# Two attentions of a four-stage block: the shift rows are issued from ScalarE's queue, and the first attention's scores become pairs

**Profiler page.** How to read it: one execution, slowest core, us unless ns; L and a number is a source line. 1 busy time by engine, 2 the same in 40 slices (tenths; PEclk the granted TensorE clock), 3 DMA queues, 4 the chain that set the end, 5 groups by cost and what they waited for, 6 DMA issues and landing times. The chain is left out here.

```text
span 3039.3 us, 52698 instructions
## 1 busy us (share of the span) xinstructions
PE 2416.7 (80%) x15697; PEld 957.9 (32%) x15768; DVE 2127.4 (70%) x4149; ACT 1694.7 (56%) x2466; POOL 1346.6 (44%) x1219
## 2 busy tenths in 40 slices
PE   3899999998996116999955888898988851499998
PEld 0222222222221113444423333333333210255554
DVE  3777778787782696888855666666656517688886
ACT  1577777776775356878832444444444320366665
POOL 6656667566621224555522224233232220366664
PEclk9899999999998558999977999898999975799999
DMA  3345455454432311222133333434433324212121
GB/s 117 108 135 147 144 151 140 141 157 133 136 114 75 119 56 53 62 66 67 54 101 81 111 115 108 120 109 120 121 105 111 95 75 173 67 63 62 62 62 49
DMA packets 271805, 310.23 MB, mean 102 GB/s; under 512 B 39664, under 2 KB 182704, under 8 KB 270384
## 3 DMA queue, kind: packets, MB, share of 16 engines
q1 hardware_dynamic: 271664, 308.59, 34.0%
HBM read 195.70 MB, written 95.42 MB: 96 GB/s over the span
## 5 line engine op out<-in xcount | busy, mean ns | idle before, releaser
L588 DVE TENSOR_REDUCE a_mx<-a_ps_m 128x2 f32<-128x1024 f32 x512 | 620.8, 1223 | 205.2 <-PE a_ps_m L416 203.7
L506 ACT ACTIVATE a_pt<-a_ps_s 128x512 f32<-128x512 f32 x1024 | 556.6, 598 | 234.0 <-PE a_ps_s L430 231.3
L2236 DVE CUSTOM_DVE_ANT_0 c_ps_m<-c_ps_m,c_hide 128x256 f32<-128x256 f32 x1024 | 403.3, 457 | 289.7 <-PE c_ps_m L2036 277.8
L2139 ACT ACTIVATE c_pt<-c_ps_s 128x1024 f32<-128x1024 f32 x256 | 262.0, 1023 | 376.6 <-PE c_ps_s L2053 376.2
L430 PE MATMUL a_ps_s<-a_qst,a_kst 49*128 49x512 f16 x1024 | 268.6, 398 | 64.8 <-DMA a_qst<-a_shift 46.3
L440 PE MATMUL a_ps_o<-a_pt,a_vt 128*32 128x512 f32 x2048 | 280.4, 620 | 0.9 <-ACT a_od L492 0.6
L416 PE MATMUL a_ps_m<-a_kst,a_qst 48*128 48x512 f16 x1024 | 239.3, 398 | 8.3 <-DVE a_mx L588 8.2
L1662 POOL TENSOR_TENSOR fint_it<-fint_g,fint_v 128x512 f32<-128x512 f32 x128 | 163.1, 1274 | 141.2 <-ACT fint_g L1503 106.6
L1282 POOL TENSOR_TENSOR fmx_it<-fmx_it,fmx_inv 128x2560 f32<-128x2560 f32 (+2 forms) x35 | 144.8, 4136 | 174.6 <-DVE fmx_inv L1220 174.6
L430 PEld LDWEIGHTS a_ps_s<-a_qst,a_kst 49*128 49x128 f16 x1024 | 72.5, 93 | 428.7 <-ACT a_pt L506 347.5
L2332 POOL TENSOR_TENSOR c_ob<-c_ob,c_rb 128x1024 f32<-128x1024 f32 x16 | 37.7, 2353 | 350.3 <-DMA c_rb<-c_recip 332.2
(11 more groups left out here) (220 smaller groups left out, 4891.6 us busy)
## 6 DMA issues: line engine op xcount, KB each, us to landing
a_values<-a_od SPq DMA_DIRECT2D x64, 256.0 KB, 2.6
c_values<-c_od SPq DMA_DIRECT2D x64, 256.0 KB, 2.2
a_qst<-a_stack_q SPq DMA_DIRECT2D x192, 64.0 KB, 2.8
a_kst<-a_stack_k SPq DMA_DIRECT2D x192, 64.0 KB, 2.8
c_qst<-c_stack_q SPq DMA_DIRECT2D x192, 64.0 KB, 2.3
a_x_t<-x SPq DMA_DIRECT2D x16, 512.0 KB, 5.7
a_c_t<-ctx SPq DMA_DIRECT2D x16, 512.0 KB, 4.5
a_swp_q<-a_raw_q SPq DMA_DIRECT2D x64, 128.0 KB, 2.1
```

The source lines that it names most:

```text
L506: nc.scalar.activation(pt[k % 2][:, 2 * pr + e, :], ps_s[e][:], ACT.Exp, scale=SCALE).then_inc(s["ex"], 1)
L588: nc.vector.reduce_max(mx[:, qc, c, :, j % PR], ps_m[r % 2][:], axis=AX.X).then_inc(s["red"], 1)
L2139: nc.scalar.activation(pt[t % 2][:], ps_s[:].rearrange("p e (r n) -> p (e r) n", n=S), ACT.Exp, scale=SCALE).then_inc(s["ex"], 1)
L2236: last = nc.vector.tensor_tensor_reduce(at, at, hide[par][:, qc, :], 1.0, HIDE, ALU.add, ALU.max, mx[:, qc, c, e, j % PR:j % PR + 1])
```

**Old kernel.**

| | before |
|---|---|
| time, median of 3 runs | 3041.09 us (3036.71 to 3041.77) |
| the profiled execution: time, span | 3041.12 us, 3039.3 us |
| busy: PE, DVE, ACT, POOL | 2416.7, 2127.4, 1694.7, 1346.6 us |
| first attention: first score matmul to last exponential's start | 97.0 to 964.9 us |
| second attention: the same | 1646.0 to 2474.0 us |
| first attention's exponentials (1,024 of 128x512) | 556.6 us busy |
| granted TensorE clock in windows from 120 to 860 us | 0.95 to 0.98 |
| granted TensorE clock in windows from 1700 to 2200 us | 0.91 to 0.93 |

**Computes.**

```python
x = x + tanh(g_xattn[0]) * L0_xattn(layernorm(x), ctx, ctx)   # 16 heads of 16 features, 512 x 512 scores, rotary
x = x + tanh(g_ffn[0])   * L0_ffn(layernorm(x))
x = x + tanh(g_xattn[1]) * L1_xattn(layernorm(x), ctx, masks) # 32 heads in 8 groups, 256 x 256 scores
x = x + tanh(g_ffn[1])   * L1_ffn(layernorm(x))
# in each attention:
scores = einsum('bdhn,bdhm->bhnm', q, k) / sqrt(HD)
prob   = softmax(scores)
out    = W @ einsum(prob, v) + bias
```

**Modification.** The two transfers of a shift row are issued by ScalarE, on its own DMA queue, after it has waited for its own copy; `shift_row` leaves SyncE's order. In the first attention the copy for the next batch's first half moves from slot 28 to 26, with the item "s" from 27 to 25, and the second half of "v", the first part of "m" and their VectorE evictions move accordingly. SyncE's order is changed in the place of the context load, of `stack(b + 2, 0)` and of some writes. The first attention's two score tiles become one PSUM tensor `ps_s`, which one exponential of 128x1024 reads; TensorE waits for that whole exponential before the next pair. In the second attention GpSimd's `split_k` goes ahead of `normalise`.

```diff
@@ attention_over_features
-             ("k", 2, 1, (15, 17)), ("v", 1, 0, (19,)), ("v", 1, 1, (21,)), ("m", -1, 0, (23, 25)),
-             ("s", 1, 0, (27,)), ("m", -1, 1, (29, 31))]
+             ("k", 2, 1, (15, 17)), ("v", 1, 0, (19,)), ("m", -1, 0, (21, 23)), ("s", 1, 0, (25,)),
+             ("v", 1, 1, (27,)), ("m", -1, 1, (29, 31))]
...
-        ps_s = [m.ps(f"ps_s{e}", [P, N], F32) for e in range(2)]
+        ps_s = m.ps("ps_s", [P, 2, N], F32)
...
-            def shift_row(b, c, par):
-
-                sp.wait_ge(s["s_free"], 2 * b + c + 1)
-                settle()
-                until(sp, "p2", 2 * SLOTS * (b - 2) + (c + 1) * SLOTS)
-                settle()
-                for e in range(2):
-                    sp.dma_start(qst[par][64 * e + ROWS:64 * e + ROWS + 1, PR * c:PR * c + PR],
-                                 shift[c][PR * e:PR * e + PR, :]).then_inc(s[f"shiftrow{c}"], 16)
...
                 if has(b):
                     values_out(b, 0)
-                    shift_row(b, 1, par)
...
                 if has(b + 1) and not first:
                     stack(b + 1, 1, 1 - par)
+                if has(b + 3) and not (fixed(b) and b == -3):
+                    load_context(b + 3)
                 if has(b):
                     values_out(b, 1)
                 if has(b + 2):
                     swap(b + 2, "k", 1)
+                    stack(b + 2, 0, par)
                     write(b + 2, "q", 1)
-                    stack(b + 2, 0, par)
-                if has(b + 3) and not (fixed(b) and b == -3):
-                    load_context(b + 3)
+                if has(b):
+                    values_out(b, 2)
                 if has(b + 2):
                     write(b + 2, "k", 1)
-                if has(b):
-                    values_out(b, 2)
-                if has(b + 1):
-                    shift_row(b + 1, 0, 1 - par)
...
+                until(pe, "ex", SLOTS * b + t)
                 for e in range(2):
-                    until(pe, "ex", 2 * SLOTS * b + 2 * t + e - 1)
                     at = slice(64 * e, 64 * e + ROWS + 1)
-                    nc.tensor.matmul(ps_s[e][:], kst[par][at, j, P * mc:P * mc + P], qst[par][at, j, :],
-                                     start=True, stop=True).then_inc(s["p2"], 1)
+                    last = nc.tensor.matmul(ps_s[:, e, :], kst[par][at, j, P * mc:P * mc + P], qst[par][at, j, :],
+                                            start=True, stop=True)
+                last.then_inc(s["p2"], 1)
...
-            def shift_copy(b, c):
+            def shift_copy(b, c, par):
                 act.wait_ge(s["s_ready"], 2 * b + c + 1)
                 until(act, f"shiftrow{c}", 32 * b)
                 nc.scalar.activation(shift[c][:], ps_x[0:2 * PR, :], ACT.Copy, scale=-1.0).then_inc(s["s_free"], 1)
+                act.wait_ge(s["s_free"], 2 * b + c + 1)
+                nc.scalar.nop().then_inc(s["settled"], 1)
+                for e in range(2):
+                    act.dma_start(qst[par][64 * e + ROWS:64 * e + ROWS + 1, PR * c:PR * c + PR],
+                                  shift[c][PR * e:PR * e + PR, :]).then_inc(s[f"shiftrow{c}"], 16)
...
+                act.wait_ge(s["p2"], SLOTS * b + t + 1)
                 if pr == 0:
                     until(act, "pv", GROUPS * b + k - 1)
-                for e in range(2):
-                    act.wait_ge(s["p2"], 2 * SLOTS * b + 2 * t + e + 1)
-                    nc.scalar.activation(pt[k % 2][:, 2 * pr + e, :], ps_s[e][:], ACT.Exp,
-                                         scale=SCALE).then_inc(s["ex"], 1)
+                nc.scalar.activation(pt[k % 2][:, 2 * pr:2 * pr + 2, :], ps_s[:], ACT.Exp,
+                                     scale=SCALE).then_inc(s["ex"], 1)
...
-                    if t == 28 and has(b + 1):
-                        shift_copy(b + 1, 0)
+                    if t == 26 and has(b + 1):
+                        shift_copy(b + 1, 0, 1 - par)
...
-                    if t in (19, 21) and has(b + 1):
-                        keep_v(b + 1, (t - 19) // 2, 1 - par)
-                    if t == 25 and has(b - 1):
+                    if t in (19, 27) and has(b + 1):
+                        keep_v(b + 1, (t - 19) // 8, 1 - par)
+                    if t == 23 and has(b - 1):
                         add_residual(b - 1, 0)
@@ attention_over_tokens: shift_row leaves SyncE, shift_copy issues, as above
...
                 if has(b + 1) and not first:
                     stack(b + 1, 1, 1 - par)
+                if has(b + 3) and not (fixed(b) and b == -3):
+                    load_context(b + 3)
...
                 if has(b + 2):
                     stack(b + 2, 0, par)
-                    write_q(b + 2, 1)
                 if has(b):
                     values_out(b, 2)
-                if has(b + 1):
-                    shift_row(b + 1, 0, 1 - par)
-                if has(b + 3) and not (fixed(b) and b == -3):
-                    load_context(b + 3)
+                if has(b + 2):
+                    write_q(b + 2, 1)
...
@@ GpSimd
+                if has(b + 2):
+                    split_k(b + 2)
                 if has(b - 1):
                     normalise(b - 1)
                     bias_residual(b - 1)
                 if has(b + 2):
-                    split_k(b + 2)
                     split_q(b + 2, 0)
```

More of the change, by code:

```diff
@@ L230, in stack @@
                 settle()
-                until(sp, "p2", 2 * SLOTS * (b - 2) + (c + 1) * SLOTS)
+                until(sp, "p2", SLOTS * (b - 2) + (c + 1) * SLOTS // 2)
                 settle()
@@ L426, in scores @@
                     pe.wait_ge(s[f"shiftrow{j // PR}"], 32 * (b + 1))
+                until(pe, "ex", SLOTS * b + t)
                 for e in range(2):
-                    until(pe, "ex", 2 * SLOTS * b + 2 * t + e - 1)
                     at = slice(64 * e, 64 * e + ROWS + 1)
-                    nc.tensor.matmul(ps_s[e][:], kst[par][at, j, P * mc:P * mc + P], qst[par][at, j, :],
-                                     start=True, stop=True).then_inc(s["p2"], 1)
+                    last = nc.tensor.matmul(ps_s[:, e, :], kst[par][at, j, P * mc:P * mc + P], qst[par][at, j, :],
+                                            start=True, stop=True)
+                last.then_inc(s["p2"], 1)
             def values(b, k, par):
                 g, mc = k // NCH, k % NCH
-                pe.wait_ge(s["ex"], 2 * SLOTS * b + 4 * k + 4)
+                pe.wait_ge(s["ex"], SLOTS * b + 2 * k + 2)
                 if mc == 0:
@@ L521, in step @@
                     if t == 10 and has(b):
-                        shift_copy(b, 1)
+                        shift_copy(b, 1, par)
                     if t == 13 and has(b + 2):
@@ L1873, in stack @@
                         sp.dma_start(qst[par][at, PR * c:PR * c + PR, :], qs).then_inc(s[f"stack{c}"], 16)
[L1875 to L1881, removed]
             def values_out(b, q):
```

**Forecast.** The prediction took TensorE to set the pace in both attentions, waiting for the shift row at batch starts because of queue order. Sum: 3041 - 134 - 48 + 45 + 22 + 15 = 2941 us, range 2875 to 3005.

**Outcome.** Faster: a run takes 3.9% less time than it did.

The changed kernel takes 2918.51 us (median of 4 runs, 2914.76 to 2931.97), the kernel before 3039.24 us beside it. The ratio is 0.9611, with a 95% interval of 0.9577 to 0.9644: 121 us less, where 100 us were forecast. The profiled execution took 2921.22 us, its span is 2919.4 us.

The account below looks back on a forecast made before the run.

Parts of the forecast that it names:

- The wait for the shift rows would go: Both attentions: nearly all of TensorE's wait at batch starts, 46.3 + 87.6 = 134 us, was expected to go.
- The clock behind each wait would come back: TensorE's matmuls behind each wait, slowed by its clock cost: 1.5 us for each of 32 batches, about 48 us saved.
- ScalarE's two issues would cost the first attention 45 us: First attention: ScalarE stands in TensorE's loop, so its copy wait and two issues are charged whole, 32 x 1.4 us.
- The issues would cost the second attention 22 us: Second attention: ScalarE has slack, so only half the cost of its waiting and issuing is charged, 22 us.
- Pairs cost nothing: Score pairs: the wider exponential takes 1.023 against 1.09 us, but TensorE waits for the whole pair; counted as zero.
- The reordering would give back 15 us: Reordered stacks and context: 15 us charged, since a removed wait tends to reappear as one on stacks or VectorE.

**Why the prediction was right, and where steps of it missed.**

The main cause of the 121 us is that the shift rows are no longer issued behind other transfers that SyncE sends and waits for in one fixed order. In the second attention one batch's rows had lain 10.3 us between their copy and their issue, and TensorE had waited 87.6 us in all; after the change it waits 0.3 us. Moving one statement of SyncE's order in the kernel before, with nothing sent elsewhere, cut that wait to 14.3 us and the time to 2981.85 us, beside 3025.72 us for the kernel before. So the cause of the wait is the place in the order, and neither a slow transfer nor the want of another queue. It is not the whole gain: with the issue alone moved to ScalarE the kernel gained 64 us, and the changed order of the other work gave about 55 more.

Point by point:

- **The wait for the shift rows would go, 134 us.** Right: 46.3 and 87.6 us fell to nothing that is listed and 0.3 us.
- **The clock behind each wait would come back, estimated at 48 us, half of it in each attention.** Half of it is shown. In the kernel before, the granted clock after one wait of 4.08 us was 0.51 from 427 to 433 us, about the lower of its two levels (1.2 GHz), and 1.00, the higher (2.4 GHz), from 433 to 440. In the second attention the 5,770 matmuls took 27 us less (717.0 to 689.7), with the granted clock at 0.99 in place of 0.92. In the first the changed kernel shows hardly any: its clock was 0.97 in place of 0.96, and without the pairs, which change how busy time is recorded, it was 0.96 and the matmuls took 817.1 us against 805.9 before. With pairs undone and SyncE issuing early they took 790.4 us there, at 0.99.
- **ScalarE's two issues would cost the first attention 45 us.** Right in size. With SyncE issuing instead, that attention took 817.6 in place of 860.0 us, 42 us less; without pairs 817.6 in place of 866.9, 49 us. This is where the first attention's gain went: with SyncE issuing early it was 50 us shorter than before (868 to 818), with ScalarE issuing 8. The make-up is less sure: the prediction charged ScalarE's time alone, but without pairs 27 of the 49 us are matmuls that took longer at a lower clock (817.1 against 790.4 us), so a part of the match may be luck. On the whole kernel SyncE's issue was worth 29 us, and 37 without pairs.
- **The issues would cost the second attention 22 us.** Wrong as far as the runs resolve: with SyncE issuing, that attention took 737 and 740 us, no less than the 730 and 731 with ScalarE. ScalarE is busy 367 of 731 us there, which leaves room for the delay.
- **Pairs cost nothing.** Right within what the runs resolve: 2918.51 against 2916.98 us with ScalarE issuing, 2889.59 against 2879.56 with SyncE, and 817.6 us for the first attention in both forms of the latter.
- **The reordering would give back 15 us, as waits on stacks or VectorE.** The size was near and the cause wrong. In the second attention 87.3 us of waiting went and TensorE's idle time fell by 69.7, so 17.6 us came back. As far as the listed waits show it, they came back as waits for GpSimd's normalised values (8.1 to 17.9 us) and for the exponentials (7.3 to 14.7), while the one for VectorE fell (13.9 to 6.0). And the reordering is not what gave them back: without it, with the issue alone moved to ScalarE, the wait for the normalised values grew to 40.0 us and the kernel took 2972.22 us, against 2916.98 with the reordering and likewise without pairs. The reordering belonged to the gain, and the prediction had counted it as a loss.

By stage, the total was met partly by luck. With the 15 us left aside, the prediction's terms come to 25 us less in the first attention and 90 in the second, and nothing elsewhere. The span's 119.9 us are 7.9 in the first, 97.0 in the second, and 15.0 outside both: 5.0 before the first attention and 11.8 between the two, less 1.8 behind the second. So the attentions gave 105 us, near the 100 forecast, because the clock that did not come back in the first and the 22 us charged for nothing in the second cancel in part; and the 15 us outside, for which the prediction had no term, make most of the 22 us by which the time came out below the forecast. Of the 11.8, some 6 are the second attention's very first shift row: from its copy to the first score matmul went 9.1 us before and 3.2 us after.

The Trainium skill's page "DMA: Bandwidth & Descriptors" (section "Issuing engines are not separate DMA queues") states that starting transfers from several engines saves only the time on the sequencer that starts them. The runs agree: SyncE, issuing early, was as good in the second attention within the scatter and better in the first. The same sentence of the Trainium skill adds that this time is usually small beside the transfer. Here each of the stack transfers took some 0.43 us to issue, but twelve of them, some 5 us in all, stood ahead of rows of 4 KB.

What stays open is which of the moves (context load, stacks, writes, GpSimd's `split_k`) shortens the wait for the normalised values, and how much of the first attention's difference of 8 us is scatter: one kernel with that attention's code of before took 848 us for it in place of 868.

**What to carry to other kernels.**

When an engine waits for a small DMA, read when its source was ready and when the transfer was issued: a gap there can be the issuing engine's order, as it was here, and moving one statement can close it before another queue is tried. A transfer issued from a compute engine takes that engine's time, so it belongs on one that has slack in that stage. After a wait is removed, look for the next one that ends as late.

**What the runs showed of the hardware.**

Two row transfers of 4 KB took ScalarE's queue 1.20 us to issue in the first attention and 1.30 us in the second; with the wait for its own copy, ScalarE stood 1.43 us before the next exponential in the first. A recorded wait is not a cost by itself: in two kernels, one with pairs and one without, whose first attention took the same 817.6 us, TensorE was recorded busy for 743.6 us in one and 790.4 us in the other, and waited 44.4 and 12.6 us for the exponentials.
